# Block kernel: probability-times-value products as one block of four steps per query tile, values in a ring of four tiles

**Trace summary.** How to read it: one execution, slowest core, us unless ns; L and a number is a source line. 1 busy time by engine, 2 the same in 40 slices (tenths; PEclk the granted TensorE clock), 3 DMA queues, 4 the chain that set the end, 5 groups by cost and what they waited for, 6 DMA issues and landing times.

```text
span 453.0 us, 11726 instructions; the slowest of 8 cores (449.6 to 453.0 us)
## 1 busy us (share of the span) xinstructions
PE 399.8 (88%) x4234; PEld 275.4 (61%) x4234; DVE 390.0 (86%) x834; ACT 320.3 (71%) x992; POOL 291.5 (64%) x282
## 2 busy tenths in 40 slices
PE   0384999688988999999999999999999999789776
PEld 0263578356855786578657865786578655655432
DVE  4887959989999999899889989998998969989661
ACT  1454649988996698569856986599658965997311
POOL 3973204664877777577757785778666755856771
PEclk9996688969999999999999999999999999999898
DMA  6985400333024422582245123522343331000201
GB/s 186 293 192 146 106 2 23 83 82 97 13 60 116 119 48 49 145 130 49 54 112 166 40 60 100 161 47 70 88 124 48 72 94 71 2 2 1 93 25 69
DMA packets 45897, 38.95 MB, mean 86 GB/s; under 512 B 29888, under 2 KB 30912, under 8 KB 45840
## 3 DMA queue, kind: packets, MB, share of 16 engines
q1 hardware_dynamic: 43872, 38.03, 32.6%
q0 software_dynamic: 416, 0.17, 0.3%
q10 hardware_dynamic: 1552, 0.01, 0.2%
HBM read 15.64 MB, written 4.19 MB: 44 GB/s over the span
## 4 chain that ended last, share of the span: by engine, by line
PE 70%; ACT 13%; DVE 8%; issue 4%; DMA 3%; SPq 1%; POOL 0%; DVEq 0%; ACTq 0%
PE wide L542 45%; PE ps_loc L588 6%; PE ps_pt L573 5%; ACT prob L893 4%; PE ps_prev L556 3%; PE ps_own L564 2%; DMA stage<-L_attn_qkv_w 2%; ACT lat_s L948 2%; PE wide L744 2%; ACT prob L884 1%; PE wide L668 1%; DVE prob_t L1473 1%; PE wide L691 1%; DVE prob L1456 1%; ACT qk_f L921 1%
## 5 line engine op out<-in xcount | busy, mean ns | idle before, releaser
L893 ACT ACTIVATE prob<-prob,ebias,scales 128x128 f32<-128x128 f32 x256 | 123.3, 482 | 2.1
L1217 POOL TENSOR_TENSOR prob<-prob,pinv 128x512 f32<-128x512 f32 x64 | 66.7, 1043 | 82.1 <-DVE pinv L1465 82.1
L542 PE MATMUL wide<-xT,wqk 128*128 128x256 f16 x768 | 95.4, 285 | 4.3 <-DVE wqk L397 4.1
L542 PEld LDWEIGHTS wide<-xT,wqk 128*128 128x128 f16 x768 | 77.7, 102 | 16.3 <-DVE wqk L397 4.1
L884 ACT ACTIVATE prob<-ps_prev 128x512 f32<-128x512 f32 x60 | 35.3, 589 | 44.9 <-PE ps_prev L559 44.9
L1149 POOL TENSOR_TENSOR qk_s<-qk_f,qk_s 128x512 f16<-128x512 f32 x32 | 38.2, 1194 | 32.6 <-DVE qk_s L1547 32.6
L1456 DVE COPY_PREDICATED prob<-own_mask,ps_own 128x512 f32<-128x512 int32 x64 | 46.7, 730 | 5.1 <-ACT prob L884 3.1
L1472 DVE TENSOR_TENSOR prob_t<-ps_pt,prev_t 128x512 f32<-128x512 f32 x64 | 42.9, 670 | 5.8 <-PE ps_pt L573 5.7
L893 ACT ACTIVATION_READ_ACCUMULATOR prob<-prob,ebias,scales 128x1 f32 x256 | 47.8, 187 | 0.0
L1460 DVE TENSOR_REDUCE negm<-prob 128x4 f32<-128x512 f32 x64 | 43.9, 686 | 2.2
L542 PE MATMUL wide<-wffn,yT 128*128 128x512 f16 x192 | 45.6, 390 | 0.0
(11 more groups left out here) (238 smaller groups left out, 850.7 us busy)
## 6 DMA issues: line engine op xcount, KB each, us to landing
q_st<-qk_s SPq DMA_DIRECT2D x96, 64.0 KB, 2.0
k_st<-qk_s SPq DMA_DIRECT2D x96, 64.0 KB, 2.0
xin<-L_attn_x SPq DMA_DIRECT2D x8, 512.0 KB, 5.5
stage<-L_attn_x SPq DMA_DIRECT2D x8, 512.0 KB, 6.0
y<-stage SPq DMA_DIRECT2D x16, 256.0 KB, 2.1
stage<-L_attn_qkv_w SPq DMA_DIRECT2D x4, 512.0 KB, 9.9
vals<-L_attn_qkv_w SPq DMA_DIRECT2D x1, 1024.0 KB, 15.8
prob_t<-L_attn_rkv_w SPq DMA_DIRECT2D x1, 512.0 KB, 12.6
```

What stands on the lines that cost most here:

```text
L542: mm = pe.matmul(outp, lhs(a, k), rhs(b, k), start=(t == 0), stop=(t == len(terms) - 1))
L893: ins = act.activation(prob[:, slot(g, s), h, :], prob[:, slot(g, s), h, :], ACT.Exp, scale=s_exp, bias=ebias[:, s % 2, h:h + 1], accum_ou ...
L1217: pool.tensor_tensor(prob[:, slot(g, s)], prob[:, slot(g, s)], pinv[:, s % 2].unsqueeze(2).to_broadcast([P, HQ, P]), ALU.mult).then_inc(no ...
```

**Old kernel.**

| | before |
|---|---|
| median of 3 runs | 454.7 us (454.7 to 455.38) |
| profiled execution, slowest core | 454.73 us, span 453.0 us |
| TensorE busy | 399.8 us (88%) |
| VectorE busy | 390.0 us (86%) |
| ScalarE busy | 320.3 us (71%) |
| GpSimd busy | 291.5 us (64%) |
| 200 to 250 us: TensorE, VectorE, ScalarE, GpSimd busy | 50.00, 46.62, 37.29, 35.54 us of 50 |
| granted TensorE clock, 100 to 400 us | 1.00 |
| `ps_loc` products (L588), whole kernel | 42.2 us busy, x1024 |
| copy of the last value tile to the other group's buffer (L940) | in the chain that ended last once, 0.52 us |

**Reference program.**

```python
def attention(x):                      # x: one sequence, 2048 x 512, after layernorm
    q, k, v = split(x @ qkv_w + qkv_b)                     # 16 heads of 32
    local = softmax(where(0 < dist <= 128, q @ k.T / sqrt(32), NEG)) @ v
    pooled = x.reshape(64, 32, 512).mean(1)                # latent tokens
    rq = x @ rq_w + rq_b                                   # 4 latent heads of 32
    rk, rv = split(pooled @ rkv_w + rkv_b)
    lat = softmax(where(latent < chunk_of_query, rq @ rk.T / sqrt(32), NEG)) @ rv
    remote = lat @ rout_w + rout_b
    gate = sigmoid(local @ gl_w + remote @ gr_w)           # one per head and token
    return (gate * local + (1 - gate) * remote) @ out_w + out_b
x = x + attention(layernorm(x))
x = x + (layernorm(x) @ int4(ffn_kernel) + ffn_bias + (layernorm(x) @ ffn_a) @ ffn_b)
```

**Modification.** It gathers the probability-times-value products: `attend` of the four head chunks of one query tile runs as one block, at step 6 for the group's first tile and at step 2 of the next group for the second, ahead of that step's turn. `prob_t` has four slots instead of two. The values lie in a ring of four tiles in place of two buffers of three, so the copy of the last tile to the other buffer (`carry`, on ScalarE) goes. The latent output is made of four products of 32 columns instead of two of 64, and stands behind the block at step 6. The two remote products move from step 2 to step 0 (their eviction from step 2 to step 1), and the latent query product from step 6 to step 4; RING is reordered with them. In the last group the order is written out by hand. A few small tiles of the prologue now share memory with `gate` and `gate_h`, and one weight is loaded to `latT`; the lines for that are left out below.

```diff
@@ -58,12 +58,13 @@
 RING = [("xt", 0, 1), ("xt", 1, 1), ("pool", 0, 1), ("v", 0, 0),
+        ("rem", 0, -1), ("rem", 1, -1),
         ("ls", 0, 0), ("vt", 0, 0), ("qk", 0, 1), ("kv", 0, 1),
-        ("rem", 0, -1), ("rem", 1, -1), ("qk", 1, 1),
+        ("qk", 1, 1),
         ("qk", 2, 1), ("gate", 0, -1), ("gate", 1, -1),
-        ("qk", 3, 1), ("rep", 0, -1), ("rep", 1, -1),
+        ("qk", 3, 1), ("rq", 0, 1), ("rep", 0, -1), ("rep", 1, -1),
         ("v", 1, 0), ("ffn", 0, -2), ("lt", 0, 0),
-        ("rq", 0, 1), ("ffn", 1, -2), ("lo", 0, 0),
+        ("ffn", 1, -2), ("lo", 0, 0),
         ("out", 0, -1), ("out", 1, -1)]
 
 LAST_RING = [
@@ -72,6 +73,8 @@
     ("lt", 0, 0), ("lo", 0, 0), ("out", 0, -1), ("out", 1, -1), ("rem", 0, 0), ("rem", 1, 0), ("gate", 0, 0),
     ("rep", 0, 0), ("gate", 1, 0), ("yt", 0, -1), ("rep", 1, 0), ("ffn", 0, -1), ("out", 0, 0), ("yt", 1, -1),
     ("out", 1, 0), ("ffn", 1, -1), ("yt", 0, 0), ("yt", 1, 0), ("ffn", 0, 0), ("ffn", 1, 0)]
+TURNED = 4
+V_TILES = 4
 X_BY_PE = 2
 Y_BY_PE = 3
 BANKS = 4
@@ -151,9 +154,9 @@
         qk_s = sb("qk_s", [P, 2, 2 * NC, GTOK], F16)
         q_st = sb("q_st", [3 * HD, 2, HQ, NC, GTOK], F16)
         k_st = sb("k_st", [3 * HD, 2, HQ, NC, GTOK], F16)
-        vals = sb("vals", [P, 2, 1 + GT_TILES, D], F32)
+        vals = sb("vals", [P, V_TILES, D], F32)
         prob = sb("prob", [P, 3, HQ, P], F32)
-        prob_t = sb("prob_t", [P, 2, 2, HQ, P], F32)
+        prob_t = sb("prob_t", [P, TURNED, 2, HQ, P], F32)
         negm = sb("negm", [P, 2, HQ], F32)
         ebias = sb("ebias", [P, 2, HQ], F32)
         psums = sb("psums", [P, 2, HQ], F32)
...
@@ -272,8 +274,8 @@
             "xres_loaded", "q_stacked", "k_stacked", "y_stored", "xtr", "xtr_out"))
         x_turned = [sem(f"x_turned{j}") for j in range(GT_TILES)]
         y_turned = [sem(f"y_turned{j}") for j in range(GT_TILES)]
-        qk_mm, qk_out, qk_hi, qk_lo, rq_mm, rq_out, v_mm, v_out, v_carried = map(sem, (
-            "qk_mm", "qk_out", "qk_hi", "qk_lo", "rq_mm", "rq_out", "v_mm", "v_out", "v_carried"))
+        qk_mm, qk_out, qk_hi, qk_lo, rq_mm, rq_out, v_mm, v_out, v_cleared = map(sem, (
+            "qk_mm", "qk_out", "qk_hi", "qk_lo", "rq_mm", "rq_out", "v_mm", "v_out", "v_cleared"))
         pool_mm, pool_hi, pool_out, rk_mm, rk_out, rv_mm, rv_out = map(sem, (
             "pool_mm", "pool_hi", "pool_out", "rk_mm", "rk_out", "rv_mm", "rv_out"))
         prev_mm, own_mm, prev_out, own_out, max_done, ebias_done, exp_done, pinv_done, norm_done, pt_mm, pt_out, \
@@ -328,6 +330,14 @@
             return (STEPS * g + s) % 3
 
+        def turned_slot(g, s):
+
+            return (STEPS * g + s) % TURNED
+
+        def v_slot(p, j):
+
+            return (GT_TILES * p + j) % V_TILES
+
         def run(body, last):
 
             for g in range(-1, NG - 1):
...
@@ -579,14 +589,16 @@
                 after(pe, pt_out, STEPS * g + s + 1)
                 if c == 0:
 
+                    if g == 0 and j == 0:
+                        pe.wait_ge(v_cleared, 1)
                     after(pe, v_out, GT_TILES * g + j + 1)
-                    after(pe, v_carried, g)
                     after(pe, loc_out, GT_TILES * g + j)
                 for side in range(2):
                     for h in range(HQ):
                         f = c * P + h * HD
-                        mm = pe.matmul(ps_loc[HD * h:HD * h + HD, c * P:c * P + P], vals[:, p, j + side, f:f + HD],
-                                       prob_t[:, s % 2, side, h, :], start=(side == 0), stop=(side == 1))
+                        mm = pe.matmul(ps_loc[HD * h:HD * h + HD, c * P:c * P + P],
+                                       vals[:, v_slot(p, j + side - 1), f:f + HD],
+                                       prob_t[:, turned_slot(g, s), side, h, :], start=(side == 0), stop=(side == 1))
                 mm.then_inc(pv_mm, 1)
 
             def turn_rows(g, parts, kind, tile):
@@ -687,9 +699,10 @@
                     after(pe, lt_out, g + 1)
                     after(pe, rv_out, g + 1)
                     ring_free(pe, g, "lo")
-                    for h in range(2):
-                        mm = pe.matmul(ring_bank(g, "lo")[2 * HD * h:2 * HD * h + 2 * HD, 0:GTOK], rv_bd[:, h, :],
-                                       latT[:, h, :], start=True, stop=True)
+                    for h in range(LH):
+                        half, t = divmod(h, 2)
+                        mm = pe.matmul(ring_bank(g, "lo")[HD * h:HD * h + HD, 0:GTOK],
+                                       rv_bd[:, half, HD * t:HD * t + HD], latT[:, half, :], start=True, stop=True)
                     ring_done(mm, "lo")
 
             def remote(g, n):
@@ -794,13 +807,13 @@
                 between = [
-                    lambda: (turn_x(g, 0), turn_x(g, 1), pool_rows(g), values(g, 0)),
+                    lambda: (turn_x(g, 0), turn_x(g, 1), pool_rows(g), values(g, 0), remote(g, 0), remote(g, 1)),
                     lambda: (latent_scores(g), latent_v_turn(g), qk(g, 0), latent_kv(g)),
-                    lambda: (remote(g, 0), remote(g, 1), qk(g, 1)),
+                    lambda: qk(g, 1),
                     lambda: (qk(g, 2), gates(g, 0), gates(g, 1)),
-                    lambda: (qk(g, 3), gate_rows(g, 0), gate_rows(g, 1)),
+                    lambda: (qk(g, 3), rq(g), gate_rows(g, 0), gate_rows(g, 1)),
                     lambda: (values(g, 1), ffn(g, 0), latent_turn(g)),
-                    lambda: (rq(g), ffn(g, 1), latent_out(g)),
+                    lambda: ffn(g, 1),
                     lambda: (project(g, 0), project(g, 1)),
                 ]
                 if g == -1:
@@ -831,10 +844,16 @@
                         spread_tops(2)
                     if g or s > 1:
                         between[s]()
-                    for act_on, back in ((turn, 2), (attend, 3)):
-                        at = steps_of(g, p, s, back)
-                        if is_group(at[0]):
-                            act_on(*at)
+                    if s == 2 and is_group(g - 1):
+                        for c in range(NC):
+                            attend(g - 1, 1 - p, NC + c)
+                    if s == 6:
+                        for c in range(NC):
+                            attend(g, p, c)
+                        latent_out(g)
+                    at = steps_of(g, p, s, 2)
+                    if is_group(at[0]):
+                        turn(*at)
 
             def last(g):
@@ -842,13 +861,13 @@
                     return steps_of(g, g % 2, s, 0)
 
-                scores(*at(0)), attend(*at(-3)), values(g, 0), turn(*at(-2)), scores(*at(1)), latent_v_turn(g)
-                values(g, 1), attend(*at(-2)), turn(*at(-1)), scores(*at(2)), remote(g, 0), remote(g, 1)
-                attend(*at(-1)), turn(*at(0)), latent_scores(g), turn_y(g, 0), scores(*at(3)), gates(g, 0)
-                gates(g, 1), attend(*at(0)), turn_y(g, 1), scores(*at(4)), turn(*at(1)), gate_rows(g, 0)
-                gate_rows(g, 1), ffn(g, 0), turn(*at(2)), attend(*at(1)), scores(*at(5)), ffn(g, 1), turn(*at(3))
-                scores(*at(6)), attend(*at(2)), turn(*at(4)), attend(*at(3)), latent_turn(g), attend(*at(4))
-                turn(*at(5)), latent_out(g), scores(*at(7)), project(g, 0), project(g, 1), turn(*at(6))
+                scores(*at(0)), values(g, 0), turn(*at(-2)), scores(*at(1)), latent_v_turn(g), attend(*at(-4))
+                attend(*at(-3)), values(g, 1), turn(*at(-1)), scores(*at(2)), remote(g, 0), remote(g, 1)
+                attend(*at(-2)), attend(*at(-1)), turn(*at(0)), latent_scores(g), turn_y(g, 0), scores(*at(3))
+                gates(g, 0), gates(g, 1), attend(*at(0)), turn_y(g, 1), scores(*at(4)), turn(*at(1)), gate_rows(g, 0)
+                gate_rows(g, 1), ffn(g, 0), turn(*at(2)), scores(*at(5)), ffn(g, 1), turn(*at(3))
+                scores(*at(6)), attend(*at(1)), attend(*at(2)), turn(*at(4)), attend(*at(3)), latent_turn(g)
+                attend(*at(4)), turn(*at(5)), latent_out(g), scores(*at(7)), project(g, 0), project(g, 1), turn(*at(6))
                 remote(g + 1, 0), remote(g + 1, 1), attend(*at(5)), attend(*at(6)), gates(g + 1, 0), turn(*at(7))
                 attend(*at(7)), gate_rows(g + 1, 0), gates(g + 1, 1), turn_y(g + 1, 0), gate_rows(g + 1, 1)
                 ffn(g + 1, 0), project(g + 1, 0), turn_y(g + 1, 1), project(g + 1, 1), ffn(g + 1, 1), turn_y(g + 2, 0)
@@ -930,15 +949,6 @@
                     act.activation(rqT[:], ring_bank(g, "rq")[:, 0:GTOK], ACT.Identity, bias=rq_bias[:],
                                    scale=s_rq).then_inc(rq_out, 1)
 
-            def carry(g):
-                p = g % 2
-                q = 1 - g % 2
-                if is_group(g) and is_group(g + 1):
-
-                    after(act, v_out, GT_TILES * (g + 1))
-                    after(act, pv_mm, STEPS * (g - 1) + NC)
-                    act.activation(vals[:, q, 0, :], vals[:, p, GT_TILES, :], ACT.Copy).then_inc(v_carried, 1)
-
```

(49 more changed lines are left out.)

**Predicted.** TensorE, without idle time and at full clock from about 110 to 350 us, was taken as the bound. Net +0.6 us in six groups (+4), less about 2.5 in the last, gave 456 us, range 447 to 461.

**Outcome.** The kernel now needs 2.5% more time.

The changed kernel takes 466.36 us (median of 8 runs, 464.99 to 467.95) against 455.04 us of the kernel before in the same rounds: a ratio of 1.0248, with a 95% interval of 1.0228 to 1.0268. That is slower, as forecast, but by 11.3 us instead of 1.3, and outside the range of 447 to 461. The profiled execution took 464.99 us; the slowest core's span is 463.3 us against 453.0.

What follows compares the result with a forecast made beforehand.

Steps and rivals of the forecast that it cites:

- The mechanism: Second value product, ring of four banks: waits for ScalarE's eviction of the last query-key block; TensorE idles about 1.9 us.
- The saving of the blocks: TensorE, each group: 1.28 us from gathered probability-times-value products plus perhaps 0.3 from the latent output, 1.6 us of 46.
- The net of a group: Each of six groups: bank waits cost more than the blocks save, net +0.6 us.
- the sum: Whole kernel: +0.6 us in each of six groups, +4, less about 2.5 in the last group; forecast 456 us.
- The remote products' move: Step 1 of a group: remote rows moved forward add perhaps 0.35 us of waiting in the same way.
- The first step that failed: TensorE, about 110 to 350 us: full granted clock, so only its own work and new waits count.
- The second step that failed: Last group: value rows no longer queue behind probability products, a 0.52 us ScalarE copy goes; gives back about 2.5 us.
- The strongest case to the other side: Seven groups: ScalarE runs ahead, new waits vanish, 1.6 us saved in each, 444 us; chance of faster 0.38.

**Why the forecast had the sign right and the size wrong.**

The change gathers the probability-times-value products in blocks of four steps and, beside that, moves a latent query product ahead of the second value product. The main cause of the loss is the second part. With only that product put back in its old place, the changed kernel took 455.3 us, level with the kernel before (ratio 1.0012, 0.9983 to 1.0041), against 466.4 us with it moved.

**The mechanism was forecast and held.** TensorE's wide results take turns in four PSUM banks. With the query product in between, the second value product reuses the bank of the last query-key block, whose eviction (the copy out of the bank, which frees it) stands in ScalarE's order behind the gates, eight latent exponentials and those of step 3. The forecast read from the trace that TensorE would wait 1.9 us; it waits 2.0 us, once in each of six groups. Having ScalarE evict that block before the exponentials of step 3 took this wait away, though only about half of the loss (two executions, ratio 1.0135, 1.0048 to 1.0222). The clock fell less often, but where it stayed up a group still took 47.0 to 47.3 us, with TensorE waiting for turned probabilities. So the late eviction is what makes the value product wait, and its removal alone does not bring the time back.

**The saving of the blocks was sized right as TensorE's work.** 1.6 us per group were forecast; TensorE's busy time fell from 46.23 to 44.96 us, 1.27 us, and two runs of products that start behind a wait are each 0.17 us slower in it (24 products in 5.35 instead of 5.18 us), so 1.6 us without them. 64 products in a block take 1.89 us where four lots of 16 took 0.57 each, and scores that no longer follow them take 0.23 instead of 0.33. The Trainium skill, TensorEngine Tiling (Array Packing), section Key Properties, says that changing the tiling mode drains TensorE. The trace agrees as far as it goes: gathering the products saves 0.13 us for each of three steps and 0.10 us for each of the four score starts of a block. That a drain is what these are is not shown.

**The net of a group was near: +0.6 us forecast, +1.09 measured** (47.32 against 46.23 us) where the clock stays up. The slower starts behind the two waits, 0.34 us, were left out of the sum. The remote products' move, 0.35 us by the forecast, measured about 0.4: with the query product put back a group takes 46.4 to 46.6 us with that move and 46.1 to 46.2 without it. The net is a small difference of two larger terms, so some luck is in the sign.

**The first step that failed: the clock was taken as 1.00 throughout.** The sum had no term for it. TensorE stands still for 2.0 us, then the granted clock is 0.56 to 0.59 over some 4 us, near 1.2 GHz, and 24 products take 7.04 us instead of 5.35. It doesn't follow every wait: 7.04, 5.35, 7.04, 5.35 and 5.35 us in groups 2 to 6 of the slowest core. On every one of the eight cores it came behind two of the five waits in groups 2 to 6; on the slowest that cost 1.69 us twice, 3.4 of the about 9 us that the sum of the forecast lacks. It is the largest single term, not the only one: 2.5 us belong to the step that follows, and about 3 to groups that cost more than 0.6 us each. A third fall, in group 1, made 12 products take 4.17 instead of 2.75 us, but when group 2's second query-key block began, the changed kernel was only 0.3 us later than the kernel before, so no loss is seen from it. The Trainium skill, TensorE: Matmul & The Clock Gate, section What's actually happening, says that a monitor sets this clock by how busy the engine has been lately. The runs agree to this extent: with the query product moved on the kernel without blocks the wait was 0.8 us, and all eight cores kept 1.00 from 110 to 350 us, while in the two kernels where ScalarE evicted earlier the clock fell behind waits of 1.76 and 1.80 us at another place. What chooses the groups in which it falls was not settled.

**The second step that failed: the last group was to give back 2.5 us.** It was put down to value products that no longer queue behind others and a ScalarE copy of 0.52 us that goes. From the second query-key block of group 6 to the end the kernel took 112.5 us against 110.2 before. The wait of group 6 and the slow start behind it explain 2.2, so nothing was given back on the slowest core. From one and the same gate of ScalarE in the last group to the end both kernels take 59.1 us. The last group is run by a chain of ScalarE's exponentials and VectorE's steps, on which that copy had been one piece of 0.52 us; which step took its place was not settled.

**The strongest case to the other side, 444 us with the waits gone, was wrong too.** With both moved products back and only the blocks, the value ring and the narrow latent output left, the kernel took 454.05 us (ratio 0.9991, 0.9954 to 1.0029). TensorE's busy time per group was 45.12 us, 1.11 less than before, but 0.95 us had become idle, 0.80 of it for the same eviction, now in front of the first product of the linear layer. Before the change TensorE reached that point late enough to find the bank free. Evicting earlier there didn't free the gain either (456.3 us, ratio 1.0051): TensorE then waited for latent probabilities from GpSimd, behind the same exponentials. So beside TensorE's 46.23 us a group had chains over ScalarE, VectorE and GpSimd that are nearly as long: with 1.11 us taken off TensorE's busy time it got shorter by 0.16 us (to 46.07), and the rest became waiting.

**The two parts made each other worse.** The query product moved without the blocks cost 1.3% (460.6 us); the blocks without any move cost nothing; both together cost 2.5%. The blocks take 1.34 us off TensorE between the gates and the value product (two steps of products and two slow score starts), while ScalarE's chain there stays as it is. So they lengthen the wait from 0.8 to 2.0 us, and behind the 0.8 us the clock did not fall in the repeated groups.

**What to carry to other kernels.**

When results share a ring of banks, a moved product changes which eviction each later product waits for: write down the result four places ahead for every entry, old and new, and time its eviction in the evicting engine's order, not by that engine's busy share (ScalarE was 68% busy and made TensorE wait 12 us). A TensorE without a gap does not mean that other engines' chains are short: here 1.11 us taken off TensorE's 46.23 us per group shortened it by 0.16. Count a gap in TensorE with what may follow it: here 2.0 us of wait drew 1.7 us of slower products behind it in two of five groups.

**What the runs showed of the hardware.**

- The granted clock fell from 1.00 to 0.56 to 0.59 after 2.0 us without products, in a kernel whose TensorE was busy for 44.96 of a group's 47.32 us, and was back at 1.00 some 4 us later. It did so behind two of five such waits on each of eight cores, and in two other kernels behind waits of 1.76 and 1.80 us; with waits of 0.8 us in the repeated groups of the kernel before plus the moved product it did not fall on any of eight cores.
- A fall of the clock does not always cost time. With the query product put back, from the second value product of group 1 to that of group 2 core 3 has such a fall (granted clock of 0.76, 0.50 and 0.89 from 130 to 136 us) and core 0 has none, and both take 44.37 us.
- A run of products started behind a wait costs 0.17 us more than the same run without one (24 products in 5.35 us instead of 5.18), even at full clock.
